# Causal attention: first-pass scores are copied to SBUF and masked there, and the shift moves in the order of the work

## What was changed

In the causal attention TensorE's mask matmul is dropped. ScalarE copies each head's 128x384 scores to one of two SBUF buffers, GpSimd masks two 128x128 diagonal blocks there, and VectorE takes the maxima from there. ScalarE's copy waits for the maxima of two heads earlier, TensorE's scores for the copy of two heads earlier. The slots move: `shift_made` is VectorE's part, `shift` TensorE's transposes, `keep_shift` VectorE's copy and the DMA. In the plain attention TensorE no longer waits for ScalarE's half of the shift before head 0, but before head 8. Two casts of constants at the start go, and one of the new buffers takes the place of two weight tiles.

```diff
 CAUSAL_AT = dict(   # step=62
-    project=[13, 18, 22, 25, 28, 31, 34, 38],
-    v=15,
-    shift=74,
-    keep_shift=75,
-    scores=[24, 27, 30, 33, 36, 39, 42, 45, 48, 51, 54, 57, 60, 63, 66, 69],
+    project=[12, 16, 22, 25, 28, 31, 34, 38],
+    v=17,
+    shift_made=73,
+    shift=77,
+    keep_shift=78,
+    keep_rest=78,
+    scores=[19, 23, 27, 31, 34, 38, 41, 44, 47, 50, 53, 56, 59, 62, 65, 68],
     shifted=[82, 85, 88, 91, 95, 98, 102, 106, 109, 112, 115, 118, 121, 124, 128, 132],
-    values=[105, 106, 116, 117, 134, 135, 138, 139],
+    values=[105, 106, 116, 117, 134, 135, 137, 138],
...
 gpsimd:
+                def scores(b, p, h):
+                    if causal:
+                        pool.wait_ge(s_kept, HEADS * b + h + 1)
+                        pool.sem_inc(cut_begun, 1)
+                        diag = masked[h % 2][:, 0:P]
+                        pool.affine_select(out=diag, in_=diag, compare_op=ALU.is_ge, fill=MASKED, base=0,
+                                           pattern=[[-1, P]], channel_multiplier=1)
+                        late = masked[h % 2][:, P:]
+                        pool.affine_select(out=late[:, P:], in_=late[:, P:], compare_op=ALU.is_ge, fill=MASKED, base=0,
+                                           pattern=[[-1, P]], channel_multiplier=1).then_inc(s_cut, 1)
 scalar:
+                def scores(b, p, h):
+                    if causal:
+                        n = HEADS * b + h
+                        act.wait_ge(s_done, n + 1)
+                        behind(act, max_done, n - 1)
+                        act.copy(masked[h % 2][:, :], ps_s[h % 2][:, 0:P + SEQ]).then_inc(s_kept, 1)
 vector:
-                    dve.wait_ge(s_done, HEADS * b + h + 1)
+                    dve.wait_ge(s_cut if causal else s_done, HEADS * b + h + 1)
-                        dve.tensor_reduce(row_max[p][:, h, 0:1], ps_s[h % 2][:, 0:P], AX_X, ALU.max)
-                        dve.tensor_reduce(row_max[p][:, h, 1:2], ps_s[h % 2][:, P:P + SEQ], AX_X,
+                        dve.tensor_reduce(row_max[p][:, h, 0:1], masked[h % 2][:, 0:P], AX_X, ALU.max)
+                        dve.tensor_reduce(row_max[p][:, h, 1:2], masked[h % 2][:, P:P + SEQ], AX_X,
 tensor:
-                    behind(pe, max_done, HEADS * b + h - 1)
+                    behind(pe, s_kept if causal else max_done, HEADS * b + h - 1)
-                        pe.matmul(out[:, 0:P], t_hi[p][:, h, 0:P], x_hi[p][:, 0:P], start=True, stop=False)
-                        pe.matmul(out[:, P:P + SEQ], t_hi[p][:, h, P:SEQ], x_hi[p][:, :], start=False, stop=False)
-                        last = pe.matmul(diagonal, ident_r, causal_r.unsqueeze(1).to_broadcast([P, CH, P]),
-                                         start=False, stop=True)
+                        pe.matmul(out[:, 0:P], t_hi[p][:, h, 0:P], x_hi[p][:, 0:P], start=True, stop=True)
+                        last = pe.matmul(out[:, P:P + SEQ], t_hi[p][:, h, P:SEQ], x_hi[p][:, :], start=True, stop=True)
...
                     if h == 0 and causal:
                         pe.wait_ge(shift_in, 16 * b + 16)
                     elif h == 0:
+                        pe.wait_ge(shift_set, 2 * b + 1)
+                    elif h == HEADS // 2 and not causal:
                         pe.wait_ge(shift_set, 2 * b + 2)
```

More of the change, by code:

```diff
@@ L69 @@
     v=18,
+    shift_made=76,
     shift=76,
     keep_shift=77,
+    keep_rest=77,
     spread_k=[13, 2],
@@ L100, in layer_norm_stats @@
 def layer_norm_stats(nc, sem, x_res, mean_var, stats, rstd, work, sums_ready=True):
-    moments, std_in, std_out = sem("moments"), sem("std_in"), sem("std_out")
+    moments, std_out = sem("moments"), sem("std_out")
+    all_moments = TILES if sums_ready else 2 * TILES
     with nc.Block() as block:
@@ L115, in _ @@
                 dve.bn_aggr(mean_var[:, t, :], stats[:, t, :]).then_inc(moments, 1)
-            dve.wait_ge(moments, TILES if sums_ready else 2 * TILES)
-            dve.tensor_scalar(rstd, mean_var[:, :, 1], LN_EPS, None, ALU.add).then_inc(std_in, 1)
+            dve.wait_ge(moments, all_moments)
+            dve.tensor_scalar(rstd, mean_var[:, :, 1], LN_EPS, None, ALU.add).then_inc(moments, 1)
             dve.wait_ge(std_out, 1)
@@ L127, in _ @@
                 work["scalar_first"](act)
-            act.wait_ge(std_in, 1)
+            act.wait_ge(moments, all_moments + 1)
             act.activation(rstd, rstd, ACT.Sqrt).then_inc(std_out, 1)
@@ L135, in layer_norm_stats, with attention @@
                 {"sync": block.sync, "gpsimd": block.gpsimd, "tensor": block.tensor}[name](work[name])
-def attention(nc, kept, causal, x_res, mean_var, rstd, stats, cst, ident, ident_r, causal_r, weights, split_w=None,
+def attention(nc, kept, causal, x_res, mean_var, rstd, stats, cst, ident, weights, split_w=None,
               later=None, ready=None, first=None):
@@ L176, in attention @@
             loaded, hi_made = sem("loaded"), sem("hi_made")
-            with nc.sbuf_tensor("a_wqk", [P, WCOLS], F32) as wqk, nc.sbuf_tensor("to_cast", [P, 2, P], F32) as to_cast:
+            with nc.sbuf_tensor("a_wqk", [P, WCOLS], F32) as wqk, nc.sbuf_tensor("to_cast", [P, P], F32) as to_cast:
                 first_loads, casts, consts_in = first
@@ L235, in attention @@
             m_row = sb("m_row", [P, HEADS, CH], F32)
+            masked = [sb("masked0", [P, P + SEQ], F32), ready.v_parts]
         else:
@@ L261, in attention @@
             m_done, cut_begun, cut_done, shift_in = sem("m_done"), sem("cut_begun"), sem("cut_done"), sem("shift_in")
+            s_kept, s_cut = sem("s_kept"), sem("s_cut")
         else:
@@ L274, in at_time @@
             def at_time(b, p, at, newest):
-                for name in ("center", "norm", "low", "v", "shift", "keep_shift"):
+                for name in ("center", "norm", "low", "v", "shift_made", "shift", "keep_shift", "keep_rest"):
                     if at == AT[name]:
@@ L334, in _ @@
                                   scores=nothing, split=nothing, shifted=nothing, values=nothing, end=nothing,
-                                  shift=nothing, keep_shift=keep_shift), sp.Fori)
+                                  shift_made=nothing, shift=nothing, keep_shift=keep_shift, keep_rest=nothing), sp.Fori)
             @block.gpsimd
@@ L378, in _ @@
                 pipeline(dict(center=center, norm=nothing, low=nothing, v=nothing, project=nothing, spread_k=spread_k,
-                              scores=nothing, split=split, shifted=shifted, values=nothing, end=nothing,
-                              shift=nothing, keep_shift=nothing), pool.Fori)
+                              scores=scores, split=split, shifted=shifted, values=nothing, end=nothing,
+                              shift_made=nothing, shift=nothing, keep_shift=nothing, keep_rest=nothing), pool.Fori)
                 if later is not None:
@@ L422, in shifted, with keep_rest @@
                                        ).then_inc(exp_done, 1)
-                def keep_shift(b, p):
+                def keep_rest(b, p):
                     if not causal:
@@ L450, in _ @@
                 pipeline(dict(center=nothing, norm=norm, low=nothing, v=nothing, project=project, spread_k=nothing,
-                              scores=nothing, split=split, shifted=shifted, values=values, end=end,
-                              shift=nothing, keep_shift=keep_shift), act.Fori)
+                              scores=scores, split=split, shifted=shifted, values=values, end=end,
+                              shift_made=nothing, shift=nothing, keep_shift=nothing, keep_rest=keep_rest), act.Fori)
             @block.vector
@@ L521, in scores, with shift_made @@
                                           AX_X, ALU.max).then_inc(max_done, 1)
-                def shift_(b, p):
+                def shift_made(b, p):
                     dve.wait_ge(max_done, HEADS * (b + 1))
@@ L567, in _ @@
                               scores=scores, split=nothing, shifted=nothing, values=nothing, end=end,
-                              shift=shift_, keep_shift=keep_shift), dve.Fori)
+                              shift_made=shift_made, shift=nothing, keep_shift=keep_shift, keep_rest=nothing), dve.Fori)
             @block.tensor
@@ L617, in scores @@
                         pe.wait_ge(proj_lo, b * UNITS + h // 2 + 1)
-                        diagonal = out[:, :].rearrange("p (n k) -> p n k", k=SEQ)[:, :, 0:P]
-                        pe.matmul(out[:, 0:P], t_hi[p][:, h, 0:P], x_hi[p][:, 0:P], start=True, stop=False)
-                        pe.matmul(out[:, P:P + SEQ], t_hi[p][:, h, P:SEQ], x_hi[p][:, :], start=False, stop=False)
-                        last = pe.matmul(diagonal, ident_r, causal_r.unsqueeze(1).to_broadcast([P, CH, P]),
-                                         start=False, stop=True)
+                        pe.matmul(out[:, 0:P], t_hi[p][:, h, 0:P], x_hi[p][:, 0:P], start=True, stop=True)
```

(17 more changed lines are left out.)

## The computation

```python
x = x + attn_a(layernorm(x))     # 16 heads of 8, sequences of 256, no mask
x = x + ffn(layernorm(x))        # 8 experts, top 2
x = x + attn_b(layernorm(x))     # causal
x = x + ffn(layernorm(x))

def attn_b(x):                   # keys and queries 128 wide, values 8 wide, 16 heads
    A = einsum('bhnd,bhmd->bhnm', q, k) / sqrt(128)
    A = softmax(where(tril(ones), A, -inf))
    return einsum('bhnm,bhmd->bnhd', A, v) @ Wp + bp
```

## Where the time went without the edit

| quantity | before |
|---|---|
| median of three runs | 844.27 us (843.21 to 844.87) |
| the profiled execution's own time, its span | 843.55 us, 841.8 us |
| PE, PEld, DVE busy over the span | 694.1, 563.9, 508.1 us |
| ACT, POOL busy over the span | 369.2, 341.1 us |
| 480 to 500 us, in the causal attention: busy PE, DVE, ACT, POOL | 19.74, 13.56, 9.29, 5.75 us of 20 |
| granted TensorE clock in the windows from 460 to 620 us | 1.00 |
| first and last copy of the shift to `neg_max` (8 batches) | 442.3 and 633.4 us |
| DMA of the shift, issue to landing, median | 2.1 us |
| POOL's select on 128x256 probabilities, mean of 128 | 410 ns |
| VectorE's two maxima of a head, 128 and 256 columns, means | 285 and 414 ns |

### Its profile

How to read it: one execution, slowest core, us unless ns; L and a number is a source line. 1 busy time by engine, 2 the same in 40 slices (tenths; PEclk the granted TensorE clock), 3 DMA queues, 4 the chain that set the end, 5 groups by cost and what they waited for, 6 DMA issues and landing times. The chain is left out here.

```text
span 841.8 us, 16858 instructions
## 1 busy us (share of the span) xinstructions
PE 694.1 (82%) x5072; PEld 563.9 (67%) x5073; DVE 508.1 (60%) x1383; ACT 369.2 (44%) x841; POOL 341.1 (41%) x492
## 2 busy tenths in 40 slices
PE   1888888898774999998089999999998526999991
PEld 1666666665474888887078887888785425888880
DVE  3757777778267455554675767676671383555554
ACT  5266666676541333332325545555454212333332
POOL 1545455446123666663002222222223025666640
PEclk9779999999955899999578999999999657999996
DMA  8500000000020111121300000000000201111115
GB/s 306 202 0 2 2 0 0 0 0 1 1 60 6 42 46 44 44 44 29 100 1 2 4 2 2 0 1 1 1 0 3 59 1 35 45 45 44 44 35 157
DMA packets 24192, 29.59 MB, mean 35 GB/s; under 512 B 4177, under 2 KB 20178, under 8 KB 23634
## 3 DMA queue, kind: packets, MB, share of 16 engines
q1 hardware_dynamic: 19026, 18.51, 6.8%
q0 software_dynamic: 5120, 10.50, 4.9%
HBM read 20.47 MB, written 8.39 MB: 34 GB/s over the span
## 5 line engine op out<-in xcount | busy, mean ns | idle before, releaser
L375 POOL TENSOR_SCALAR_AFFINE_SELECT cw_probs<-cw_probs 128x256 f32<-128x256 f32 x128 | 52.2, 410 | 154.5 <-ACT cw_probs L417 154.0
L1305 POOL DMA_INDIRECT y_dram<-m_ys,m_dst_row x80 | 78.8, 985 | 69.3 <-DVE m_ys L1255 69.3
L1216 ACT COPY m_hid_t<-m_ps 128x256 f32<-128x256 f32 x80 | 29.8, 373 | 155.9 <-PE m_ps L1175 155.9
L853 POOL DMA_INDIRECT m_xs<-xn_dram,m_src_row x80 | 77.5, 969 | 45.5 <-issue 20.7
L520 DVE TENSOR_REDUCE a_row_max<-a_ps_s 128x2 f32<-128x512 f32 x128 | 85.0, 685 | 16.4 <-PE a_ps_s L627 14.8
L1183 PEld LDWEIGHTS m_ps<-down_w,m_hid_t 128*128 128x128 f32 x640 | 82.8, 191 | 11.0 <-issue 4.8
L1183 PE MATMUL m_ps<-down_w,m_hid_t 128*128 x640 | 85.2, 276 | 1.3 <-DVE m_hid_t L1247 1.3
L417 ACT ACTIVATE cw_probs<-c_ps_st 128x512 f32<-128x512 f32 (+1 forms) x128 | 62.7, 493 | 52.3 <-PE c_ps_st L578 49.2
L357 POOL TENSOR_TENSOR a_k_st<-a_k_all,consts 96x256 fp32r<-96x256 f32 x128 | 73.8, 612 | 29.1 <-DVE a_k_all L508 29.1
L421 ACT ACTIVATE a_probs<-a_ps_st 128x512 f32<-128x512 f32 x128 | 73.2, 597 | 18.6 <-PE a_ps_st L661 17.1
L1247 DVE COPY m_hid_t<-m_ps 128x256 f32<-128x256 f32 x80 | 34.0, 425 | 56.9 <-PE m_ps L1175 56.9
(11 more groups left out here) (235 smaller groups left out, 1847.5 us busy)
## 6 DMA issues: line engine op xcount, KB each, us to landing
m_y<-y_dram SPq DMA_DIRECT2D x16, 256.0 KB, 4.9
gate_lo<-in_gate_w SPq DMA_DIRECT2D x1, 2048.0 KB, 10.0
up_lo<-in_up_w SPq DMA_DIRECT2D x1, 2048.0 KB, 15.0
down_w<-in_down_w SPq DMA_DIRECT2D x1, 2048.0 KB, 19.5
xn_dram<-m_xn SPq DMA_DIRECT2D x8, 256.0 KB, 2.4
m_xs<-xn_dram,m_src_row POOLq DMA_INDIRECT x80, 2.6
y_dram<-m_ys,m_dst_row POOLq DMA_INDIRECT x80, 2.3
cw_probs<-in_c_wqT SPq DMA_DIRECT2D x1, 1024.0 KB
```

The lines of the kernel that those rows point to most:

```text
L375: pool.affine_select(out=diag, in_=diag, compare_op=ALU.is_ge, fill=0.0, base=0, pattern=[[0, 2], [1, P]], channel_multiplier=-1).then_inc ...
L853: pool.indirect_dma_start(out=xs[t % RING][:, :], out_offset=None, in_=xn_dram[:, :], in_offset=bass.IndirectOffsetOnAxis(ap=src_row[:, t: ...
L1305: pool.indirect_dma_start(out=y_dram[:, :], out_offset=bass.IndirectOffsetOnAxis(ap=dst_row[:, t - 2:t - 1], axis=0), in_=ys[(t - 2) % RIN ...
```

## On the chip

New time over old: 1.041, so slower.

| | before | after |
|---|---|---|
| median | 843.76 us (4 runs, with one beside the run after) | 877.74 us (4 runs, 876.3 to 880.59) |
| ratio of after to before | | 1.041 (95%: 1.0392 to 1.0429) |
| profiled execution, its span | 843.55, 841.8 us | 876.3, 874.5 us |
| causal attention, first centred x to last bn_stats | 417.6 to 660.6 us, 243.0 | 416.3 to 693.2 us, 276.9 |
| between the first and the last copy of the shift, per batch | 27.3 us | 31.2 us |

A forecast was written before the change was run, and what follows sets the result against it. TensorE was taken to bound the causal attention: -15 us (mask matmuls) + 7 (shift's DMA) + 3 (collisions) - 3 (plain attention) = -8 us, 836.3 us, range 827 to 846.

The forecast's parts named there:

- TensorE bounds the stage, and the mask matmuls save 15 us: Causal attention: TensorE busy 19.74 of 20 us; sixteen mask matmuls per batch, 0.12 us each, save 15 us over eight batches.
- The shift's DMA is waited for, 7 us: Causal attention, new slots: less work stands behind the shift's transposes, so TensorE waits 0.9 us per batch, 7 us in all.
- the sum: Whole kernel: -15 + 7 + 3 - 3 = -8 us, giving 836.3 us.
- The loop of copy, selects and maxima over two buffers takes 2.1 us against 2.5 us, and collisions cost 3 us: Causal attention: loop about 2.1 us against two heads' 2.5 us; ScalarE collisions reach TensorE, 0.4 us per batch, 3 us.
- Full clock: Causal attention: TensorE's busy 19.74 of 20 us was stated at full clock; no term for a clock change.
- The plain attention gains 3 us: Plain attention: TensorE stood 3.7 us for ScalarE's half of the shift; most of that, 3 us, goes.
- The way to slower: Causal attention: loop takes 3 us under load, each head 0.25 us more, 128 heads lose 32 us; near 865 us; chance 0.21.

## Afterwards

### Why the prediction was wrong

It forecast 836.3 us, 8 us faster; the kernel took 877.74 us, 34 us slower. The main cause of the slowdown is the order of work where one batch meets the next. With the mask made by ScalarE and GpSimd, a head's maxima come later, by a copy (0.48 us) and two selects (0.54 us together). Among the last heads of a batch stand the steps that start the next one: GpSimd's bias add, which waits for VectorE's centred x, ahead of the selects of head 14, and VectorE's x_lo (the low half of the next batch's input) behind the maxima of head 15. TensorE's first projection needs x_lo and waits for it. Putting GpSimd's bias add behind the last selects brought the kernel to 865.74 us, making x_lo before head 15's maxima brought it to 866.77 us, and both together to 853.23 us, with every copy and select still there: 24.5 of the 34 us.

The runs with parts left out give the account, each against the one above it. All but the first two have the change's other parts too (the plain attention, the start), worth about 1 us of the third row's step by the plain attention's length:

| kernel | us | step |
|---|---|---|
| before | 843.06 | |
| before, with only the causal attention's new slots | 853.35 | +10.3 |
| no mask in the first pass, maxima from PSUM, other parts in | 840.84 | -12.5 |
| with ScalarE's copies | 847.28 | +6.4 |
| with GpSimd's selects, bias add behind the last of them | 865.74 | +18.5 |
| the change, bias add in slot 0 | 877.74 | +12.0 |

Point by point:

- *TensorE bounds the stage, and the mask matmuls save 15 us.* The mechanism was right. One matmul costs 0.099 us of TensorE's busy time, 12.7 us for 128, where the prediction read 0.12 us off the spacing of two matmuls; without them the kernel with the new slots was 12.5 us faster, about 1 us of it from the plain attention.
- *The shift's DMA is waited for, 7 us.* Right in kind and about in size: with the new slots alone TensorE waited 7.8 us for it, where it had waited 1.8 us, and after the whole change 5.1 us. The slots alone cost 10.3 us: the wait for the DMA grew by 6.0 us, and the first projection, moved ahead of the shift's transposes into the very slot in which VectorE makes x_lo, waits for x_lo, 4.8 us against 0.9 us. That wait was not in the sum.
- *The loop of copy, selects and maxima over two buffers takes 2.1 us against 2.5 us, and collisions cost 3 us.* This is the step that failed. The loop keeps pace: from the scores of head 4 to those of head 12 a batch took 10.0 us after the change, and as long with copies and selects left out; TensorE waited only 5.6 us for copies in the whole stage. But the time of one head's way was only compared with the pace of the heads, and what stands behind it at the batch's end was put at nothing. There the way counts in full: from head 12 to head 4 of the next batch it took 21.9 us, and 17.0 us without copies and selects. TensorE waited 19.8 us for x_lo, where before it was 0.9 us, and 7.4 us more for the centred x (29.2 less 21.8 us). By the table copies, selects and the bias add's place cost 6.4 + 18.5 + 12.0 = 36.9 us, where the sum had 3 us.
- *GpSimd's queue was put at nothing.* Only the length of two selects was counted (0.45 us; they took 0.54 us). GpSimd has 108.9 us of work in 218.2 us and is far from full. But its bias add, which waits for VectorE's centred x, stands in its program between the selects of heads 13 and 14, and the select of head 14 started 1.8 us after its copy was done. The Trainium skill ("PSUM — Partial Sum Buffer", section "Engine vs sequencer instructions") says that the queues of ScalarE, VectorE and GpSimd are strictly first in, first out; the trace agrees, as this select waited 1.8 us with its input ready.
- *Full clock.* The prediction took it for given. After the change TensorE stood for 1.02 and 2.66 us at a boundary, with one short burst between, and the granted clock in the next 3.8 us was 0.56, mostly the lower level of 1.2 GHz. Over the seven batches between the first and the last copy of the shift it was 0.93 where it had been 0.99; 218.2 x 0.07 less 191.1 x 0.01 is some 13 us of full-clock time, an upper bound for the cost. An estimate by busy time comes near it: the same matmuls kept TensorE busy for 188.45 us after the change and for 176.47 us, at 0.99, with copies and selects left out, 12.0 us less. With bias add and x_lo both moved it stayed at 0.99. The Trainium skill ("TensorE: Matmul & The Clock Gate", section "HAM oscillation — how this bites in real kernels") tells of a kernel in which a wait for DMA between bursts of matmuls throws the clock back each time; this trace agrees for waits on another engine, with 0.56 behind them.
- *The plain attention gains 3 us.* The wait for ScalarE's half of the shift did go, but before these matmuls TensorE was idle for 7.5 us, most of it for the exponentials, where it had been 6.5 us. The stage, from its first centred x to its last update of x_res, took 216.1 and 214.5 us in the two kernels with the old wait and 213.2 to 215.1 us in the six with the new one: about 1 us at the means, within the spread.
- *The way to slower.* The prediction gave it 0.21 and about 865 us, by a loop that costs every head 0.25 us more, 32 us before the gains. The loss, 36.9 us by the table, is near that and does come from the maxima's longer way, but it falls once per batch, not per head: the eight heads from 4 to 12 took 10.0 us with the loop and without it. That the size is near is luck.

What stays open: of the 18.5 us that the selects cost with the bias add out of their way, making x_lo earlier gave 12.5 back; the other 6.0 us were not taken apart by a run. With both moved, the wait for the centred x is still there: 29.6 us, of which 22.0 are the stage's start, against 22.1 us without the selects, so that wait is the likely home of the rest, which is not shown. No run kept the clock full while TensorE waited, so the clock's share is a bound and an estimate.

### What to carry to other kernels

When a step is moved from a full engine to idle ones, its time is hidden only while the full engine has other work to do: compare the new way's length with the pipeline's pace, and, where the pipeline drains or turns over, with what stands next in every queue. In a fixed order, look for an instruction that waits for another engine and stands ahead of one that somebody waits for, as the bias add here; moving it gave 12.0 us. A gap in TensorE's work is dearer than it is long if the clock falls behind it, as here to 0.56 over 3.8 us.

### What the runs showed of the hardware

GpSimd's select on 128x128 float32 took 0.295 us against 0.41 us for 128x256, so two small ones cost more than a large one. VectorE's maximum over 256 columns took 409 ns from SBUF and 414 ns from PSUM: reading the copy instead of PSUM gained nothing to speak of. GpSimd's selects beside it did not slow it: with the selects left out it took 409 ns too.
